# Gelu keys, causal similarity maximum and LoRA feed-forward on eight cores: one PSUM bank moved from transposes to similarities, W read in 4 KB rows, new instruction orders

### What is the reference?

```python
# x: 4 x 4096 x 1024 f32
out = gelu(layernorm(x))                      # tanh form
key = out / norm(out)
sim = key @ key.T                             # 4096 x 4096, for each sequence
seq_sim = max over earlier tokens of sim      # strictly causal
ema_sim = key @ ema / norm(ema)
familiarity = w_seq * seq_sim + (1 - w_seq) * ema_sim
gate = 1 - alpha + alpha * exp(-tau * familiarity)
h = x + out * gate
z = layernorm(h)
base = z @ weight.T                           # 1024 x 1024
g = softmax(z @ gate_w.T)                     # 8 experts
t = z @ U.T                                   # 8 x 16
y = h + base + (1/16) * sum_e g_e * V_e @ t_e
```

### What was edited?

- PSUM has eight banks. psq gets four instead of three, so that a similarity step waits for the maximum four steps back; ptr gets one instead of two, so that each transpose turn waits for the copy of the turn before it. The second half of the last slot's z is transposed into a psq bank.
- The W input lies in DRAM as its plain transpose. Each half of wTb is read as 512 rows of 4 KB; before, each partition read one run of 16 KB. The bytes are the same.
- The second half of the first xo tile is loaded by SyncE's queue instead of ScalarE's, ahead of which the tables load now stands.
- Which engine normalises or copies some of the tiles changes (NORM, EVAC, ZEVAC), and the call lists of all five engines are in another order. GpSimd issues both halves of W together, after ug, behind the norms of slot 2; before, the first half went out ahead of those.

```diff
-NORM = "DADAADADDAAAAAAAADAAADAAADDDDDDD"
-EVAC = "DDADDA------------------------AA"
-ZEVAC = "AD------------A"
+NORM = "DADAADDDAAAAAAAAAAAADAADAAADDDAA"
+EVAC = "DDDDDA------------------------AD"
+ZEVAC = "DA------------D"
 KMOVE = "PPPPPPSSSSSSSSSSSSSSSSSSSSSSSSPP"
 ZMOVE = "PPSSSSSSSSSSSSP"
-TURNS = ("o0 x0 o1 x1 o2 x2 z0 z1 o15 x15 z14 h0 h1").split()
+TURNS = ("o0 x0 o1 x1 o2 x2 z0 z1 o15 x15 z14 h0").split()
...
-    wtd = nc.dram_tensor("wt", [128, NCHUNK, D], F32, kind="ExternalInput").ap()
+    wtd = nc.dram_tensor("wt", [D, D], F32, kind="ExternalInput").ap()
...
-    psq = ex.enter_context(nc.psum_tensor("psq", [128, 3, 512], F32))
+    psq = ex.enter_context(nc.psum_tensor("psq", [128, 4, 512], F32))
     psb = ex.enter_context(nc.psum_tensor("psb", [128, 2, 512], F32))
     psf = ex.enter_context(nc.psum_tensor("psf", [128, 512], F32))
-    ptr = ex.enter_context(nc.psum_tensor("ptr", [128, 2, NCHUNK, 128], BF16))
+    ptr = ex.enter_context(nc.psum_tensor("ptr", [128, NCHUNK, 128], BF16))
...
-    def bank(kind, p):
-        return TURNS.index(kind + str(p)) % 2
+    last_half = psq[:, 2, :].bitcast(BF16).rearrange("p (c f) -> p c f", f=128)
 
...
+                e.dma_start(xo[:, 0, 512:1024], xd[2048:2176, 512:1024]).then_inc(d_x0[3], 16)
...
-            e.dma_start(wTb[:, 4 * j:4 * j + 4, :], wtd[:, 4 * j:4 * j + 4, :]).then_inc(d_w[j], 16)
+            e.dma_start(wTb[:, 4 * j:4 * j + 4, :],
+                        wtd[512 * j:512 * j + 512, :].rearrange("(c q) o -> q c o", q=128)).then_inc(d_w[j], 16)
...
-        var1(0, 0); rstd1(0, 0); shift1(0, 0); constants(); var1(0, 1); rstd1(0, 1); shift1(0, 1)
-        floor1(0, 0); var1(1, 0); inverse1(0, 0); rstd1(1, 0); var1(1, 1); shift1(1, 0)
-        rstd1(1, 1); floor1(0, 1); shift1(1, 1); inverse1(0, 1); base_weights(0); lora_weights()
-        var1(2, 0); var1(2, 1); rstd1(2, 0); rstd1(2, 1); ema_norm(); shift1(2, 0); shift1(2, 1)
-        floor1(1, 0); floor1(1, 1); inverse1(1, 0); inverse1(1, 1); var(3); rstd(3); gate_weights()
-        shift(3); floor1(2, 0); inverse1(2, 0); floor1(2, 1); base_weights(1); inverse1(2, 1)
...
+        var1(0, 0); rstd1(0, 0); shift1(0, 0); var1(0, 1); constants(); rstd1(0, 1); shift1(0, 1)
+        var1(1, 0); rstd1(1, 0); floor1(0, 0); ema_norm(); shift1(1, 0); inverse1(0, 0)
+        floor1(0, 1); inverse1(0, 1); var1(1, 1); rstd1(1, 1); var1(2, 0); shift1(1, 1)
+        rstd1(2, 0); shift1(2, 0); gate_weights(); floor1(1, 0); var1(2, 1); rstd1(2, 1)
+        shift1(2, 1); base_weights(0); base_weights(1); inverse1(1, 0); var(3); floor1(1, 1)
+        inverse1(1, 1); rstd(3); shift(3); floor1(2, 0); floor1(2, 1); inverse1(2, 0)
...
-            if len(taken) > 2:
-                e.wait_ge(*read_out(TURNS[len(taken) - 3]))
-            return ptr[:, bank(kind, p), :, :]
+            if len(taken) > 1:
+                e.wait_ge(*read_out(TURNS[len(taken) - 2]))
+            return ptr
...
-            if n >= 3:
-                e.wait_ge(q_red, n - 2)
+            if n >= 4:
+                e.wait_ge(q_red, n - 3)
             first = kcol(t0, s)
             for c in range(NCHUNK):
-                mm = e.matmul(psq[:, n % 3, 0:w + ema], kT[:, c, own_col(m):own_col(m) + 128],
+                mm = e.matmul(psq[:, n % 4, 0:w + ema], kT[:, c, own_col(m):own_col(m) + 128],
                               kT[:, c, first - ema:first + w], start=(c == 0),
                               stop=(c == NCHUNK - 1 and not diagonal), skip_group_check=True)
...
-            pt = take_bank("h", o)
+            if o == 0:
+                pt = take_bank("h", 0)
+            else:
+                e.wait_ge(q_red, QF[NP])
+                pt = last_half
...
-        ema_square_sum(); key_transposes(0, 0); key_transposes(0, 1); key_transposes(1, 0)
-        similarity(0, 0); similarity(0, 1); key_transposes(1, 1); similarity(1, 0)
-        similarity(1, 1); key_transposes(2, 0); key_transposes(2, 1); similarity(2, 0)
-        similarity(2, 1); similarity(3, 0); z_transposes(0); similarity(3, 1); lora_gate(0)
-        similarity(3, 2); similarity(4, 0); similarity(4, 1); similarity(4, 2); base(0)
-        similarity(4, 3); gated_transpose(0); z_transposes(1); similarity(5, 0); lora_out(0)
...
+        ema_square_sum(); key_transposes(0, 0); key_transposes(0, 1); similarity(0, 0)
+        similarity(0, 1); key_transposes(1, 0); similarity(1, 0); key_transposes(1, 1)
+        key_transposes(2, 0); similarity(1, 1); key_transposes(2, 1); similarity(2, 0)
+        similarity(2, 1); similarity(3, 0); similarity(3, 1); similarity(3, 2); similarity(4, 0)
+        similarity(4, 1); z_transposes(0); similarity(4, 2); similarity(4, 3); lora_gate(0)
+        base(0); similarity(5, 0); z_transposes(1); similarity(5, 1); gated_transpose(0)
...
-        stats(0, 0); moments(0, 0); ema_square(); stats(0, 1); moments(0, 1); stats(1, 0)
-        moments(1, 0); stats(1, 1); ema_sum(); moments(1, 1); scalars(); stats(2, 0); stats(2, 1)
-        moments(2, 0); moments(2, 1); stats(3, 0); stats(3, 1); normalise(0, 0); stats(4, 0)
-        moments(3, 0); moments(3, 1); key_evac(0, 0); normalise(1, 0); ema_keys(); key_evac(0, 1)
-        stats(4, 1); moments(4, 0); stats(5, 0); step_max(0, 0); step_max(0, 1); key_evac(1, 1)
-        first_max(); stats(5, 1); moments(4, 1); gate_power(0); step_max(1, 0); stats(6, 0)
-        normalise(2, 1); moments(5, 0); moments(5, 1); gate_mix(0); step_max(1, 1); moments(6, 0)
-        slot_max(1); stats(6, 1); h_add(0); gate_power(1); key_evac(2, 0); moments(6, 1)
-        normalise(3, 1); h_stats(0); h_moments(0); stats(7, 0); normalise(4, 0); step_max(2, 0)
-        stats(7, 1); step_max(2, 1); step_max(3, 0); slot_max(2); gate_mix(1); gate_power(2)
-        moments(7, 0); h_add(1); step_max(3, 1); gate_mix(2); logit_max(0); moments(7, 1)
...
+        stats(0, 0); moments(0, 0); stats(0, 1); ema_square(); moments(0, 1); stats(1, 0)
+        ema_sum(); moments(1, 0); scalars(); stats(1, 1); stats(2, 0); moments(1, 1)
+        normalise(0, 0); moments(2, 0); stats(2, 1); key_evac(0, 0); ema_keys(); moments(2, 1)
+        stats(3, 0); stats(3, 1); stats(4, 0); key_evac(0, 1); step_max(0, 0); moments(3, 0)
+        moments(3, 1); stats(4, 1); normalise(1, 0); stats(5, 0); stats(5, 1); key_evac(1, 0)
+        normalise(2, 1); step_max(0, 1); moments(4, 0); moments(4, 1); stats(6, 0); first_max()
+        key_evac(1, 1); gate_power(0); stats(6, 1); normalise(3, 0); key_evac(2, 0)
+        normalise(3, 1); step_max(1, 0); moments(5, 0); moments(5, 1); gate_mix(0); moments(6, 0)
+        step_max(1, 1); stats(7, 0); slot_max(1); step_max(2, 0); h_add(0); step_max(2, 1)
+        h_stats(0); gate_power(1); moments(6, 1); moments(7, 0); h_moments(0); stats(7, 1)
+        gate_mix(1); step_max(3, 0); step_max(3, 1); step_max(3, 2); slot_max(2); h_add(1)
+        gate_power(2); moments(7, 1); h_stats(1); step_max(4, 0); h_moments(1); z_evac(0)
...
-        e.dma_start(xo[:, 0, 512:1024], xd[2048:2176, 512:1024]).then_inc(d_x0[3], 16)
...
-    wT = np.ascontiguousarray(W.T.reshape(NCHUNK, 128, D).transpose(1, 0, 2))
+    wT = np.ascontiguousarray(W.T)
```

More of the change, by code:

```diff
@@ L262, in sp_program @@
         load_own(6); load_other(6); load_own(7); load_other(7); key_move(3, 0); key_move(3, 1)
[L263 to L272, removed]
+        key_move(4, 0); load_own(8); key_move(4, 1); load_other(8); key_move(5, 0); key_move(5, 1)
+        load_other(9); load_own(9); key_move(6, 0); load_own(10); load_own(11); key_move(6, 1)
+        load_other(10); store(0); z_move(2); key_move(7, 0); load_other(11); key_move(7, 1)
+        z_move(3); store(1); key_move(8, 0); load_own(12); load_other(12); key_move(8, 1)
+        load_other(13); z_move(4); load_own(13); key_move(9, 0); store(2); load_own(14)
+        key_move(9, 1); load_other(14); store(3); z_move(5); key_move(10, 0); key_move(10, 1)
+        load_other(15); store(4); load_own(15); key_move(11, 0); z_move(6); key_move(11, 1)
+        store(5); key_move(12, 0); z_move(7); key_move(12, 1); key_move(13, 0); z_move(8); store(6)
+        z_move(9); store(7); key_move(13, 1); key_move(14, 0); key_move(14, 1); store(8)
+        z_move(10); z_move(11); z_move(12); store(9); store(10); z_move(13); store(11); store(12)
         store(13); store(14); store_half(0); store_half(1)
@@ L407, in pool_program @@
[L407 to L412, removed]
@@ new lines, in pool_program @@
+        gate_exp(3); gate_exp(4); h_var(2); h_rstd(2); h_shift(2); softmax_exp(1); floor(7); var(8)
+        inverse(7); h_var(3); rstd(8); h_rstd(3); shift(8); h_shift(3); softmax_exp(2); floor(8)
+        inverse(8); softmax_exp(3); var(9); rstd(9); shift(9); gate_exp(5); var(10); h_var(4)
+        h_rstd(4); h_shift(4); rstd(10); floor(9); inverse(9); shift(10); gate_exp(6); var(11)
+        softmax_exp(4); h_var(5); h_var(6); h_rstd(5); h_rstd(6); rstd(11); h_shift(5); floor(10)
```

(130 more changed lines are left out.)

101 lines of the change are left out of this document (10 added, 91 removed).

### What did one profiled run look like?

How to read it: one execution, slowest core, us unless ns; L and a number is a source line. 1 busy time by engine, 2 the same in 40 slices (tenths; PEclk the granted TensorE clock), 3 DMA queues, 4 the chain that set the end, 5 groups by cost and what they waited for, 6 DMA issues and landing times.

```text
span 252.7 us, 4780 instructions; the slowest of 8 cores (248.5 to 252.7 us)
## 1 busy us (share of the span) xinstructions
PE 205.8 (81%) x1234; PEld 110.0 (44%) x1234; DVE 183.4 (73%) x441; ACT 124.2 (49%) x162; POOL 103.6 (41%) x206
## 2 busy tenths in 40 slices
PE   0002840199898999979999999999999999999984
PEld 0002730055454545534645445454464545455541
DVE  0599473799979999797788787667678658844643
ACT  2379939249797925746480736272472130221040
POOL 0389425067547247235154512725445413130300
PEclk9999977579999999999999999999999999999999
DMA  5999999973998994997976042470354040441024
GB/s 107 319 324 274 198 248 204 133 105 107 231 259 218 166 268 113 272 187 172 262 162 156 3 80 88 127 127 15 114 82 83 0 104 23 150 160 67 0 86 166
DMA packets 46249, 37.65 MB, mean 149 GB/s; under 512 B 39056, under 2 KB 39184, under 8 KB 45968
## 3 DMA queue, kind: packets, MB, share of 16 engines
q1 hardware_dynamic: 45072, 34.09, 54.8%
q0 software_dynamic: 576, 2.64, 6.6%
q10 hardware_dynamic: 576, 0.63, 0.7%
HBM read 22.16 MB, written 8.39 MB: 121 GB/s over the span
## 4 chain that ended last, share of the span: by engine, by line
PE 41%; DMA 21%; issue 12%; DVE 11%; ACT 7%; POOL 5%; SPq 1%; DVEq 1%; ACTq 1%; POOLq 0%
PE psq L467 27%; DMA xo<-x 12%; PE psb L512 8%; DMA xm<-x 6%; DVE cmax L656 3%; POOL lexp L368 3%; DMA y<-gm 3%; ACT junk L859 2%; ACT go L851 2%; PE psb L543 1%; PE psb L526 1%; DVE st L623 1%; PE psf L497 1%; ACT gm L851 1%; DVE gm L737 1%
## 5 line engine op out<-in xcount | busy, mean ns | idle before, releaser
L467 PE MATMUL psq<-kT 128*128 128x512 bf16 (+6 forms) x672 | 130.1, 348 | 15.4 <-DVE kT L639 12.4
L467 PEld LDWEIGHTS psq<-kT 128*128 128x128 bf16 x672 | 62.9, 101 | 71.6 <-issue 19.3
L656 DVE TENSOR_REDUCE cmax<-psq 128x1 f32<-128x512 f32 (+3 forms) x84 | 47.3, 577 | 10.3 <-PE psq L467 9.2
L512 PE MATMUL psb<-wTb,z2T 128*128 128x512 bf16 x224 | 50.6, 379 | 0.0
L884 ACT ACTIVATE z2tok<-gm,hnb,hrs 128x1024 bf16<-128x1024 f32 x15 | 18.5, 1236 | 43.3 <-POOL hnb L361 43.3
L368 POOL TENSOR_TENSOR lexp<-cE,lsub 128x8 f32<-128x8 f32 x15 | 25.1, 1673 | 34.1 <-DVE lsub L709 34.1
L851 ACT ACTIVATE gm<-xm,nb,rs 128x1024 f32<-128x1024 f32 x15 | 18.5, 1233 | 28.8 <-POOL nb L333 15.9
L512 PEld LDWEIGHTS psb<-wTb,z2T 128*128 128x128 bf16 x224 | 21.5, 98 | 24.1
L851 ACT ACTIVATE go<-xo,nb,rs 128x1024 f32<-128x1024 f32 x16 | 19.7, 1228 | 1.9 <-POOL nb L309 1.8
L443 PE MATMUL ptr<-tablesb,ktok 128*128 128x128 bf16 x64 | 6.8, 276 | 16.5 <-DVE ktok L633 16.5
L688 DVE SCALAR_TENSOR_TENSOR gm<-gm,gate,xm 128x1024 f32<-128x1024 f32 x15 | 19.1, 1275 | 0.9 <-DVE gate L681 0.9
(11 more groups left out here) (113 smaller groups left out, 251.8 us busy)
## 6 DMA issues: line engine op xcount, KB each, us to landing
xm<-x SPq DMA_DIRECT2D x15, 512.0 KB, 9.1
xo<-x SPq DMA_DIRECT2D x15, 512.0 KB, 7.7
y<-gm SPq DMA_DIRECT2D x15, 512.0 KB, 3.8
wTb<-wt POOLq DMA_DIRECT2D x2, 1024.0 KB, 14.7
y<-gm SPq DMA_DIRECT2D x2, 256.0 KB, 2.2
kT<-ktok SPq DMA_TRANSPOSE x24, 3.9
ugb<-ug POOLq DMA_DIRECT2D x1, 272.0 KB, 12.7
xm<-x ACTq DMA_DIRECT2D x1, 256.0 KB, 5.8
```

The lines of the kernel that those rows point to most:

```text
L467: mm = e.matmul(psq[:, n % 3, 0:w + ema], kT[:, c, own_col(m):own_col(m) + 128], kT[:, c, first - ema:first + w], start=(c == 0), stop=(c ...
L512: e.matmul(ps[:, o, :], z2T[:, m % 2, c, :], wTb[:, c, 512 * o:512 * o + 512], start=(c == 0), stop=False, skip_group_check=True)
L656: e.reduce_max(cmax[:, m, j:j + 1], psq[:, n % 3, ema:ema + 128 * tiles], axis=AX.X).then_inc(q_red, 1)
```

### How long did it take before?

| | before |
|---|---|
| time, median of 3 | 255.69 us (254.63 to 255.84) |
| profiled execution: time, span of the slowest core | 254.29 us, 252.7 us |
| spans of the 8 cores | 248.5 to 252.7 us |
| busy: PE, DVE, ACT, POOL | 205.8, 183.4, 124.2, 103.6 us |
| similarities L467 on PE | 130.1 us busy, 15.4 idle before them |
| products with W, L512 on PE | 50.6 us busy, 0.0 idle |
| step maxima L656 on DVE | 47.3 us busy, 10.3 idle before them |
| PE busy in 30 to 40, 40 to 50, 50 to 60 us | 3.80, 0.73, 10.00 us |
| DVE busy in the same | 7.43, 4.35, 9.24 us |
| granted PE clock in the same | 0.83, 0.52, 0.80 |
| DVE busy in 60 to 80 us | 18.27 of 20 us |
| PE busy in 230 to 253 us | 18.12 of 23 us |

### What was expected?

TensorE was taken to decide most of the span, idle before 50 us behind VectorE's key copies. 255.7 minus about 5 (wait), 0.5 (clock) and 1 (banks) gave about 249.2 us; predicted 249.5 us, range 243.5 to 256.5 us.

### Faster or slower?

New time over old: 0.9913, so faster.

| | before | after |
|---|---|---|
| time, median (range) of 13 runs each | 254.78 us (253.27 to 257.85) | 252.48 us (251.36 to 254.11) |
| ratio to before | | 0.9913, 95% interval 0.9886 to 0.994 |
| profiled execution: time, slowest span | 254.29, 252.7 us | 254.07, 252.5 us |
| spans of the 8 cores, mean | 250.57 us | 249.00 us |

The change is faster by 0.9%, where 249.5 us, 2.4%, was forecast.

The account below looks back on a forecast made before the run.

Parts of the forecast that it names:

- The gain that was forecast for the start: Before 50 us, TensorE's idle time behind VectorE's key copies shrinks: about 5 us of wait, 0.5 us of clock.
- The tile: xo tile issued at 24.38 us: with W in 4 KB runs it takes 10 to 14 us instead of 21.54.
- The premise that W's first half would start some 7 us later: Loading of W at the start: its first half is issued some 7 us later, leaving x a larger share.
- The worth of the tile: TensorE's wait before slot 2: 8 to 10 us freed, 3 to 4 given back, about 5 us booked.
- gave back 3 to 4 us: Deduction from the freed wait: VectorE near full from 50 to 80 us, key norms and copies still behind the tile.
- The reading of the start: TensorE's idle time before 50 us was spent behind copies of transposed keys into kT, 12.4 us in two waits.
- The clock: First similarity block after the long wait ran on a cold clock, 2.73 against 2.19 us; 0.5 us gain booked.
- The banks, 1 us: Fourth similarity bank gives 1 to 2 us at most, as banks held back only 1.8 us; 1 us booked.
- The strongest way to the other side: W halves issued together hold the tile as before, shallower transposes add 2 to 3 us: 258 us; slower given 0.16.

### Why was the prediction wrong?

**What set the outcome.** The change made the kernel 0.9% faster (252.48 against 254.78 us), and as far as the times tell, the whole of it belongs to the fourth similarity bank and the new orders together: with these kept and W read in 16 KB runs again the kernel took 252.14 us. In the profiles of the change nearly all of the gain lies behind the first product with W, about 1.5 of the 1.57 us by which the mean span of the cores fell. The gain that was forecast for the start did not arrive at that milestone, which stood at 61.85 us before and at 62.27 us after, with one small step of 0.5 us moved ahead of it. The main cause is W's traffic. Until about 50 us the DMA engines work off x and W together, and slot 3's keys reach TensorE by DMA transposes through the same engines. With the change the first of these was sent at 34.8 to 38.1 us and took 12.8 to 14.1 us; with seven eighths of W's traffic left out it took 3.2 to 3.6 us, TensorE ran on without a gap and the kernel took 244.19 us, 8.3 us less than the change.

**The tile: right.** The prediction said that W in rows of 4 KB leaves x a larger share, so that the late xo tile lands in 10 to 14 us instead of 21.54. It took 11.68 us. With the 16 KB runs put back under the new orders it took 17.7 to 21.1 us on the eight cores, so the row length did it, not the order. The premise that W's first half would start some 7 us later was off: on the slowest cores W's halves went out at 17.9 and 30.1 us before and at 22.7 and 23.6 us with the change, the first 4.8 us later and the second 6.5 us earlier. The Trainium skill, "DMA: Bandwidth & Descriptors", section "Queues, rings and completion order", says that an engine takes turns between queues a whole packet at a time. By that rule, the trace agrees as far as it shows: with pieces of W a quarter as long, W's halves took 22.8 us instead of 18.0 us and x took less.

**The worth of the tile, about 5 us of wait and 0.5 us of clock: the step that failed.** The prediction took the 8 to 10 us by which the tile comes sooner as freed, and gave back 3 to 4 us for VectorE and the chain of norms behind the tile. That was not the next limit, and the transfers due next had no term in the sum. VectorE's work was done, slot 2's steps ran 9.7 us earlier on the mean of the cores (38.28 against 47.95 us), and then TensorE waited 7.7 us on the slowest core, and up to 9.5 us on the others, for the DMA transposes of slot 3. On core 0 the first of them went out at 41.5 us before, at 35.6 us with the change and at 46.0 us with the 16 KB runs put back, and landed at 49.2, 49.6 and 50.4 us. Sent sooner into a full set of engines, it did not land sooner. With the row length put back alone, the kernel took 252.14 us, as fast as the change: of the 5 us the rows brought nothing. As the only change to the kernel before they brought 0.4%, with an interval that ends at 0.9999.

The reading of the start was incomplete as well. TensorE's longest waits before 50 us were put down to the copies of transposed keys alone, 12.4 us, but a larger sum stands in the list of TensorE's waits before the change (us in total, times, longest us):

```profile
PE ptr L443 <- DVE ktok L633: 16.5, 3, 12.5
```

That is waiting for the normalised tokens, with 12.5 us of it over at 22.65 us, before the late tile was even sent. The tile could free none of that part.

**The clock went the other way.** The prediction booked 0.5 us of gain for the clock behind the wait. Slot 2's first block took 2.78 us on the slowest core with the change, where it had taken 2.73 us, so nothing came in there. The long wait moved rather than shrank: before, one of 5.2 to 9.3 us ended between 44.6 and 49.8 us, ahead of slot 2; with the change one of 7.7 to 9.5 us ended between 48.7 and 52.0 us, ahead of slot 3. The granted clock in 50 to 60 us fell with it from 0.85 to 0.73, as means of the cores. On core 0 the same sixteen matmuls of slot 3 took 6.11 us behind that wait, and 3.20 us in the kernel with 16 KB runs, where slot 2's work ran just ahead of them. The Trainium skill, "TensorE: Matmul & The Clock Gate", section "HAM oscillation — how this bites in real kernels", describes a kernel whose waits for data send TensorE back to the 1.2 GHz level; the 6.11 us, nearly twice 3.20, agree. Filling 5.4 us of the wait with unused matmuls raised the clock in 50 to 60 us to 0.81 only and left the time at 253.17 us. On core 0 the slow clock is 2.9 us of the loss there and the wait itself 9.1 us.

**The banks, 1 us: too small, and wrong in kind.** The prediction gave the fourth similarity bank 1 us, from 1.8 us of waiting for maxima on the slowest core; the new orders had no term. The bank alone, under the old orders, gave a ratio of 1.0013 (0.9979 to 1.0047), because those orders hardly ever ran into the third: by core, TensorE waited 0 to 1.8 us for maxima in the whole span. Under the new orders, going back to three banks made it 273.13 us, 7.7% slower than before the change, with some 15 us of waiting for maxima. Bank and orders together, with W in 16 KB runs as before, took 252.14 us where the kernel before, run beside it, took 254.64 us. So the gain is neither the bank's nor the orders' own: under the new orders TensorE runs into VectorE's maxima unless there is a fourth bank, and the pair is worth 2.5 us.

Where the pair's gain arises is only in part shown. TensorE's idle time between the first product with W and the last transposes fell from 3.24 to 1.59 us with the change, but only to 2.79 us with the pair and the 16 KB runs. Another 0.45 us came between the last two transposes and the last gate logits (2.03 to 1.58 us). That stretch stayed at 2.03 us with the banks alone and was 1.65 us with the new orders and three banks, so there it is the orders.

**The strongest way to the other side** was that both halves of W, issued together, would hold the tile as long as before. They did not; they held the transposes instead. The reason had been found, one transfer too early.

**Left open.** How the two loads of W would do if sent behind slot 4's transposes was not tried. Neither was which of the reordered calls brought the gain of bank and orders together.

### What carries over to other kernels?

When one transfer ends a wait, list the transfers that are due next through the same engines, and ask when the backlog itself is worked off; that time bounds the gain. Here it was got round by work for the waiting engine that needs no transfer, and moved by taking bytes away: transposing one slot's keys on TensorE gave 1.6 us more than the change (four executions, with an interval that overlaps), and leaving out seven eighths of W gave 8.3 us. A buffer count and an order of instructions are one choice: measure them together, since either alone can read as nothing or as a large loss.

### What did the runs show of the hardware?

- A DMA transpose of one key tile took 3.2 to 3.6 us with most of W's traffic left out, and 12.8 to 14.1 us beside the full loads of W.
- The length of the contiguous pieces of one queue changed what another got: an x tile of 512 KB took 9.0 to 11.8 us beside W in 4 KB rows, and 17.7 to 21.1 us beside 16 KB runs of the same bytes.
- The granted clock in the record and the length of the matmuls can differ. On core 0 of the kernel with 16 KB runs the record stands at 1.00 across gaps of 4.72 and 4.89 us, yet the eight matmuls of 385 columns behind them took 2.78 us. That is what they took behind the gap of 9.27 us before the change (2.73 us), and nearly twice the 1.48 us of eight such matmuls where TensorE had been busy. The lengths show the slower level there, whatever the record says.
